# Direct rows of the pair blocks stored one channel per transfer instead of one row phase per transfer

## The edit

A piece of a pair block has 64 partitions (16 channels of 4) by 16 rows of 256 f32, 1 MB in all. Before, GpSimd stored it in 4 transfers, one for each row phase rr: 16 partitions (every fourth) by 16 rows, 256 KB. Now it stores it in 16 transfers, one for each channel: 4 neighbouring partitions by 16 rows, 64 KB. In either form each row is 1 KB of 256 elements in DRAM. The counts that ScalarE and the end of the program wait for follow from it. The strips' stores stay where they are and as they are, and so do the diagonal blocks, whose direct rows ScalarE issues in the old form.

```diff
 PIECE_DMAS = Q * 16
+PIECE_STORES = C * 16
 ALL_DIAGONAL = DIAG_BLOCKS * PIECES // 2 * PIECE_DMAS
-ALL_DIRECT = PAIR_BLOCKS * PIECES // 2 * PIECE_DMAS
+ALL_DIRECT = PAIR_BLOCKS * PIECES // 2 * PIECE_STORES
...
+            def store_row_channels(at_block, kk, cs):
+                r, s = at_block
+                for c in cs:
+                    rows = out_m[c, bass.ds(r * M_BLOCK + kk * 2 * M_UNIT, 2 * M_UNIT), :, bass.ds(s * B, B)]
+                    slot = result[UPPER + c * Q:UPPER + (c + 1) * Q, (kk % 2) * PIECE:(kk % 2 + 1) * PIECE]
+                    pool.dma_start(rows.rearrange("m q s -> q m s"), slot.rearrange("p (m s) -> p m s", s=B)).then_inc(direct_stored[kk % 2], 16)
...
                     pool.wait_ge(evacuated, p * UNITS + (2 * kk + 2 + FREE))
-                    store_piece(pool, here, kk, False)
+                    store_row_channels(here, kk, range(C))
...
-                        slot, before = (k // 2) % 2, p * (2 * PIECE_DMAS) + (k // 4) * PIECE_DMAS
+                        slot, pieces = (k // 2) % 2, p * 2 + k // 4
                         if not diag:
-                            wait_if(act, direct_stored[slot], before)
+                            wait_if(act, direct_stored[slot], pieces * PIECE_STORES)
                         elif first_diag and k < 4:
                             act.wait_ge(direct_stored[slot], ALL_DIRECT)
                         else:
-                            act.wait_ge(diagonal_stored[slot], before - ALL_DIRECT)
+                            act.wait_ge(diagonal_stored[slot], (pieces - PAIR_BLOCKS * PIECES // 2) * PIECE_DMAS)
```

## What the kernel has to compute

```python
x = x + _L0_conv_ref(_gn(x), L0_conv_weights, L0_conv_bias)
# _L0_conv_ref: sum over the 15 set partitions of {i0, i1, o0, o1} of an einsum
#   'bc<in letters>, (eye / ones), co -> bo<out letters>' / denom, plus sum(bias)
# two of the partitions keep the whole matrix: X[c, i, j] and its transpose X[c, j, i];
# the others use row sums, column sums, the diagonal, the trace and the total.
```

## Where the time went without the edit

| | |
|---|---|
| device time, median of 3 (lowest to highest) | 3558.86 us (3538.7 to 3565.16) |
| profiled execution, its own time | 3550.99 us |
| its span | 3549.3 us |
| busy: PE, DVE, ACT, POOL | 1915.5, 1706.1, 1253.0, 569.7 us |
| mean granted TensorE clock | 0.727 |
| chain that ended last | DMA 58%, PE 19%, ACT 9%, ACT's queue 7% |
| direct row stores by GpSimd | 448 of 256 KB, 14.2 us from issue to landing (median) |
| strip stores by GpSimd in pair blocks | 448 of 256 KB, 16.8 us |

### Profiler output for the unedited kernel

The page is one execution under the profiler, slowest core; times in us unless marked ns, Lnnn a source line. Parts: engine busy times, 40 slices in busy tenths (PEclk is TensorE's granted clock), DMA queues, the critical chain, the costliest instruction groups (busy, mean ns, idle before and its releaser), DMA issues.

```text
span 3549.3 us, 26778 instructions
## 1 busy us (share of the span) xinstructions
PE 1915.5 (54%) x5594; PEld 705.4 (20%) x5594; DVE 1706.1 (48%) x2150; ACT 1253.0 (35%) x2840; POOL 569.7 (16%) x996
## 2 busy tenths in 40 slices
PE   6666666755555464455546554654545544434443
PEld 0000000222222222222212221221222222212221
DVE  7777777544354444444444444444444543322332
ACT  5666565432232333222223332332322322222232
POOL 0000000012122222222222222222222222010001
PEclk7676676677777777777777777777777777666766
DMA  9999999799999999999999999999999999777787
GB/s 407 422 421 421 421 421 422 196 188 221 172 208 215 200 204 201 203 213 200 190 206 219 209 204 197 222 220 211 211 180 218 205 200 178 140 140 135 122 128 97
DMA packets 462584, 815.22 MB, mean 230 GB/s; under 512 B 66062, under 2 KB 369166, under 8 KB 429710
## 3 DMA queue, kind: packets, MB, share of 16 engines
q0 software_dynamic: 76288, 247.53, 35.1%
q1 hardware_dynamic: 195856, 409.30, 34.4%
q10 hardware_dynamic: 190334, 157.36, 23.3%
HBM read 545.59 MB, written 268.44 MB: 229 GB/s over the span
## 4 chain that ended last, share of the span: by engine, by line
DMA 58%; PE 19%; ACT 9%; ACTq 7%; issue 5%; DVE 0%; SPq 0%; POOLq 0%; POOL 0%; DVEq 0%
DMA mixed_in<-in_x 42%; PE psum L584 15%; DMA turned<-in_x 10%; DMA out<-result 7%; ACTq L285 6%; ACT mixed_in L427 5%; ACT result L497 3%; PE psum L590 3%; ACTq L281 1%; ACT mixed_in L422 0%; ACTq L412 0%; PE psum L567 0%; PE psum L565 0%; ACTq L408 0%; ACT result L424 0%
## 5 line engine op out<-in xcount | busy, mean ns | idle before, releaser
L584 PE MATMUL psum<-mixed_in,mix 128*128 128x512 f32 (+3 forms) x2304 | 1251.8, 699 | 1363.0 <-DMA mixed_in<-in_x 1175.1
L497 ACT ACTIVATE result<-psum,per_row_now 128x256 f32<-128x256 f32 (+3 forms) x2304 | 828.5, 470 | 1830.7 <-issue 895.3
L779 DVE STREAM_TRANSPOSE turned<-result 64x2048 f32<-64x2048 f32 x224 | 516.0, 2303 | 1193.9 <-ACT result L497 1172.5
L584 PEld LDWEIGHTS psum<-mixed_in,mix 128*128 128x128 f32 x2304 | 533.3, 244 | 1970.5 <-issue 1828.1
L680 DVE STREAM_TRANSPOSE mixed_in<-turned 64x2048 f32<-64x2048 f32 (+3 forms) x288 | 613.2, 2130 | 55.8 <-DMA turned<-in_x 46.9
L281 POOL DMA_DIRECT2D out<-result x448 | 252.4, 564 | 2399.5 <-ACT result L497 2375.3
L530 PE MATMUL psum<-turned,result 128*32 128x512 f32 x2048 | 417.8, 904 | 223.6 <-DMA turned<-in_x 223.6
L634 DVE BATCH_NORM_STATS2 result<-turned 128x6 f32<-128x512 f32 x640 | 394.6, 679 | 0.0
L590 PE MATMUL psum<-along_now,spread 96*128 96x512 bf16 (+3 forms) x1152 | 280.3, 367 | 0.0
L359 POOL DMA_DIRECT2D out<-turned x448 | 261.2, 584 | 71.2 <-issue 50.9
L422 ACT ACTIVATE mixed_in<-turned 128x2048 bf16<-128x2048 f32 x96 | 183.3, 1910 | 230.0 <-DMA turned<-in_x 230.0
(11 more groups left out here) (96 smaller groups left out, 149.9 us busy)
## 6 DMA issues: line engine op xcount, KB each, us to landing
turned<-in_x SPq DMA_DIRECT2D x256, 1024.0 KB, 14.1
turned<-in_x SPq DMA_DIRECT2D x480, 256.0 KB, 21.7
mixed_in<-in_x ACTq DMA_DIRECT2D x472, 256.0 KB, 15.6
out<-result POOLq DMA_DIRECT2D x448, 256.0 KB, 14.2
out<-turned POOLq DMA_DIRECT2D x448, 256.0 KB, 16.8
out<-result ACTq DMA_DIRECT2D x32, 256.0 KB, 10.0
turned<-in_x SPq DMA_DIRECT2D x32, 192.0 KB, 12.2
mixed_in<-in_x ACTq DMA_DIRECT2D x32, 192.0 KB, 13.2
```

The costliest lines, as they stand in the source:

```text
L497: one = nc.scalar.activation(result[:, lo + c0:lo + B], banks[:, m, c0:], ACT.Identity, bias=per_row_now[:, par, k * M_UNIT + m:k * M_UNIT ...
L584: nc.tensor.matmul(banks[j], mix[:, :], mixed_flat[:, lo:lo + BANK].rearrange("p (m s) -> p m s", s=B)[:, :, c0:], start=True, stop=False, ...
L779: return v.transpose(unit_strips(LOWER, par, k, 0), unit_side(result, LOWER, k, 0).rearrange("p m (b s) -> p m b s", s=32))
```

## On the chip

Faster: a run takes 5.3% less time than it did.

The kernel after took 3364.05 us (median of 9 runs, 3358.94 to 3380.24) against 3555.29 us before (10 runs): a ratio of 0.9473, 95% interval 0.9453 to 0.9493. That is 191 us faster, more than the range of the forecast held.

The account below looks back on a forecast made before the run. Transfers were taken to bound the pair blocks, the chain going through the direct loads. Loads gaining 1 us a piece, capped at 120 us, less 45 us for completions, gave about 60 us net: 3,500 us, between 3,400 and 3,670.

Parts of the forecast that it names:

- The relief of the loads: Pair blocks: stores paced over 9.4 us leave loads more of the engines; the 27 us fall by some 2, 1 us a piece.
- The cap of 120 us: Pair blocks: the DMA share of 0.95 limits what faster loads can gain to about 5% of the stage, 120 us.
- The transfers set the pace, not an engine: Pair blocks, about 2,395 us: DMA share 0.95 at 205 GB/s, and no engine busy over 55%.
- Issuing takes 9.4 us instead of 2.35, and GpSimd has room: GpSimd, each piece: 16 issues at 0.59 us each; strips' stores move back 7 us; it idled 15 to 17 us ahead.
- Neither this nor a slot of `result` reaches the chain: Longer issuing stays off the chain; a slot is wanted again about 30 us after issue, against 9.4 plus 14 to landing.
- Completions cost 0.4 us a piece and engine, 45 us in all: Pair blocks: 12 more completions a piece on each engine, estimated at 0.4 us a piece, 45 us in all, against the gain.
- The rival: Pair-block stores: worse engine use or dearer completions; 1 us more a piece, 112 us, gives 3,670; slower by over 1%: 0.32.

## Looking back

### Why the forecast of 3,500 us was too slow by 136 us

The main cause of the gain: the direct rows of a piece used to go out as 4 transfers of 256 KB within 2.35 us, each writing 16 channels side by side, 16 MB apart in DRAM, and that burst held up the loads that TensorE waits for. The change cuts them into 16 transfers of 64 KB over 11 us. The same small paced transfers at the old places in DRAM, all 16 channels in each, took 3385 us against 3519 us before on the same chip, a gain of 134 us or 3.7%, with TensorE's wait for the loads down from 8.5 to 7.5 us a piece; the whole change gave 5.3%, and 6.0% in a second series. The remaining 1.5 to 2.2 points come with one channel per transfer. Part of the cut is pace: the four old transfers spread 3 us apart, with size and place kept, gave 1.6%. Whether size or the still finer pace gave the rest was not separated.

The steps that failed are two terms of the sum and one bound. The relief of the loads was put at 1 us a piece, 112 us, less 45 us for completions, 67 us in all: the cut alone gave 134. One channel per transfer was put at nothing or a loss: the change gave 57 us more than the cut, in another series. The cap of 120 us did not hold against 191.

TensorE's waits show where the time went. In 800 us of pair blocks, us a piece (24 matmuls are a piece; the last column is the gain in device time over 112 pieces):

| kernel | waits for loads | waits for ScalarE | both, less than before | device time |
|---|---|---|---|---|
| before | 8.5 | 0.6 | | |
| four old transfers, 3 us apart | 7.0 | 1.7 | 0.5 | 0.5 |
| 16 small transfers, old place | 7.5 | 0.4 | 1.3 | 1.2 |
| the change | 4.1 | 3.5 | 1.6 | 1.7 |
| four old transfers, neighbouring rows | 5.9 | 0.7 | 2.5 | 2.4 |

- *The transfers set the pace, not an engine.* Right. With the direct rows written to neighbouring rows of one channel (a kernel that puts them in wrong places of their block), and no other line changed, the kernel took 3255 us against 3519 us, with no instruction of an engine removed. What was not seen is how much one choice in the stores held: a MB of stores took 79 us of DMA engine time before and 43 us in that run. A detail was misread: between two loads of the chain lie 13 to 14 us of TensorE and issuing, not some 12.

- *Issuing takes 9.4 us instead of 2.35, and GpSimd has room.* Half right: 11.05 us for 16, 0.69 each, where four of the old ones took 2.35 us, 0.59 each. The room was used up: GpSimd had waited for ScalarE ahead of all 40 pieces of 800 us, and after the change it did so ahead of 23 of 42.

- *Neither this nor a slot of `result` reaches the chain.* Wrong. In 800 us of pair blocks ScalarE waited 180 us for direct stores of the slot it wanted, where it had been 4.9 us, and VectorE 133 us for strips' stores. TensorE's wait for ScalarE rose from 24 to 146 us with it. The slack of a slot had been reckoned from the median landing of 14 us; the longest direct store took 32 us to land in the kernel after, and many were issued late.

- *Paced stores leave the engines to the loads.* Right in direction, and too small by a factor of three for the whole change. The loads on the chain fell from 26 to 29 us to 17 to 24, about 6 us and not 2, and TensorE's waits for them in 800 us fell from 341 to 171 us. With the cut alone that wait fell only from 8.5 to 7.5 us a piece, so most of the shorter loads came together with one channel per transfer, and there 2.9 of the 4.5 us a piece went into the wait for ScalarE. Moving only the strips' stores back by 4 us gave nothing (ratio 0.9994).

- *The DMA share of 0.95 caps the gain at 5% of the stage, 120 us.* This step failed. The share adds up records that can overlap, so it is no fraction of a capacity: the kernel before itself had a share of 1.01 at 419 GB/s in its statistics stage. After the change 222 GB/s passed in the pair blocks where 205 did, 8.3% more. The share went to 1.01, but 0.05 of that are records of 16 bytes; the records with data took 93.4% of the engines' time before and 93.3% after. What changed is what they carried in it, 72.8 us of engine time for a MB before and 67.6 after. With the new place in DRAM the share was 0.90 at 240 GB/s.

- *Completions cost 0.4 us a piece and engine, 45 us in all.* No run shows that term as device time. In engine time the completion records (4 bytes each) took 0.3 us more a piece on each engine, and the change brought more than completions: records of 16 bytes, 48 for each of its 1,792 transfers in the pair blocks, which took another 1.0 us a piece on each engine. The small transfers from 16 partitions have none of them. The split with its completions gained time at both places, 3.7% at the old one and about 1.7% at the new one, so completions cost less than the split gives; what the records of 16 bytes cost was not isolated. The page "DMA: Bandwidth & Descriptors" of the Trainium skill, in the section on why a DMA increments its semaphore by 16, says that a transfer uses the largest number of engines, up to 16, that divides the slowest dimension of both its sides, here 4, and that a transfer from GpSimd still posts a completion from all 16. A transfer of 4 partitions that leaves 12 engines without data would agree with the count of 48, at 4 such records each; the traces here don't name the engine of a record.

- *The rival: 64 KB on four neighbouring partitions uses the engines worse.* It did not make the kernel slower, but there is something in it. On one chip the kernel after ran at 0.9402 of the kernel before, and transfers of the same 64 KB, from 16 partitions to one channel, at 0.9105. These two differ in the number of partitions, in the extra records (5% of the engines' time in the pair blocks), in the issue time of a piece (11.05 against 9.52 us) and in the pitch between the rows that follow each other in one partition (32 KB against 128 KB); which of them counts stays open.

What the place in DRAM costs, the kernel before shows only beside another: 16 partitions written to rows 16 MB apart need 79 us of engine time for a MB, over direct rows and strips together, and 43 us when the direct rows go 8 KB apart. The median 4 KB record of GpSimd's stores took 165 ns before and 159 in that run; those over 400 ns went from 28% to 2%. The section "Latency and other measured facts" of "DMA: Bandwidth & Descriptors" in the Trainium skill has a line on row pitches that are large powers of two: copies issued by SyncE or ScalarE at a partition pitch of 4 or 8 MiB ran at half the rate of those at 512 KiB, and it names DRAM channels hit in lock step as an inference. The runs here agree in kind, at 16 MB and for stores by GpSimd. The mechanism was not shown here either: the run moved the pitch inside a partition too, and a padded pitch was not tried.

### What to carry to other kernels

Before sizing a change to transfers, look at what neighbouring partitions of one transfer write: if they go to places a large power of two apart, as with one channel per partition, the place may cost more than size and pace, as it did here, and a run that writes the same bytes to neighbouring rows shows it, though its output is of no use. Where loads on the chain share the engines with stores, a burst of large stores is worth cutting up as long as the issuing engine has idle time. Don't take a DMA share near 1 for a ceiling; compare engine time for a MB, by queue, and see first how much of it very small records hold.

### What was not expected of the hardware

- The DMA share of a window reached 1.01 at 222 GB/s and 1.03 at 236 GB/s (2300 to 2700 us of the kernel after), as it does at 419 GB/s in the statistics stage (1.01), and the pair blocks ran at 0.88 with 243 GB/s when small transfers went to the new place.
- The direct rows' place in DRAM changed the engine time of a MB of all of GpSimd's stores by a factor of 1.8 (79.0 to 43.4 us), although half of those bytes are strips' stores that were not touched. The median record hardly changed; the slow ones went.
- Every transfer from 4 partitions brought 48 records of 16 bytes besides its completions, 5% of the engines' time in the pair blocks; transfers of the same size from 16 partitions brought none.
- A transfer of a quarter of the bytes is little or no cheaper to issue: GpSimd took 0.563 us for one of 256 KB from 16 partitions, 0.514 us for one of 64 KB from 16, and 0.622 us for one of 64 KB from 4. In a row, with the gaps between them, it is 0.59, 0.595 and 0.69 us.
